# The last feature stage of a four-layer graph network: chunk by chunk in split single-pass products, or in one full-precision pass over all tiles

**Profiler page.** The page is one execution under the profiler, slowest core; times in us unless marked ns, Lnnn a source line. Parts: engine busy times, 40 slices in busy tenths (PEclk is TensorE's granted clock), DMA queues, the critical chain, the costliest instruction groups (busy, mean ns, idle before and its releaser), DMA issues.

```text
span 3352.2 us, 60968 instructions
## 1 busy us (share of the span) xinstructions
PE 3165.9 (94%) x20577; PEld 2979.1 (89%) x20577; DVE 2146.2 (64%) x3917; ACT 1319.1 (39%) x2473; POOL 917.5 (27%) x969
## 2 busy tenths in 40 slices
PE   6998999999998999999998999999998988899998
PEld 6886778888887989999997999999997887899997
DVE  7898556667687631116877720126778866499998
ACT  1354233333323121114445511114446530488885
POOL 1103634454545320004545500004546400000000
PEclk9999999999998999999998999999999989899997
DMA  3134344323222353337776653337777610400001
GB/s 83 46 96 133 112 134 103 77 61 109 56 51 68 85 159 102 104 88 238 243 242 217 205 151 95 104 94 244 240 235 234 201 70 3 82 23 15 21 17 47
DMA packets 166617, 392.60 MB, mean 117 GB/s; under 512 B 34819, under 2 KB 103984, under 8 KB 166410
## 3 DMA queue, kind: packets, MB, share of 16 engines
q0 software_dynamic: 47200, 173.39, 17.2%
q1 hardware_dynamic: 81726, 153.75, 16.3%
q10 hardware_dynamic: 37484, 62.75, 6.1%
HBM read 290.42 MB, written 99.38 MB: 116 GB/s over the span
## 4 chain that ended last, share of the span: by engine, by line
PE 73%; DVE 13%; issue 5%; ACT 4%; DMA 2%; SPq 1%; DVEq 1%; ACTq 0%; POOL 0%; POOLq 0%
PE bank L776 10%; PE bank L2023 10%; PE bank L2025 10%; PE bank L2024 10%; PE bank L1065 6%; PE bank L1879 4%; PE bank L798 4%; PE bank L1949 4%; DVE arena L856 3%; PE bank L1085 3%; PE bank L870 3%; PE bank L887 2%; PE bank L2108 2%; DVE arena L862 2%; DMA arena<-y_late,idx_slot 1%
## 5 line engine op out<-in xcount | busy, mean ns | idle before, releaser
L2023 PE MATMUL bank<-w_hi,xT_hi 128*125 128x384 f32 x1920 | 651.0, 339 | 0.0
L2025 PE MATMUL bank<-w_hi,xT_lo 128*125 128x384 f32 x1920 | 649.4, 338 | 0.0
L2024 PE MATMUL bank<-w_lo,xT_hi 128*125 128x384 f32 x1920 | 649.4, 338 | 0.0
L1681 ACT COPY arena<-bank 125x384 f32<-125x384 f32 x320 | 153.7, 480 | 794.4 <-PE bank L2025 767.1
L932 POOL DMA_INDIRECT arena<-y_early,edges x204 | 229.7, 1126 | 837.6 <-DMA y_late<-arena 321.4
L1006 DVE SCALAR_TENSOR_TENSOR row_lo<-arena,edges,row_hi 128x768 fp32r<-128x768 f32 x300 | 304.0, 1013 | 123.9 <-ACT row_hi L975 84.1
L2486 DVE CAST w_hi<-w_raw 128x2304 fp32r<-128x2304 f32 x35 | 48.0, 1373 | 518.3 <-PE bank L2025 512.1
L850 ACT ACTIVATE arena<-arena,low 125x1250 f32<-125x1250 f32 x170 | 227.7, 1340 | 330.4 <-DVE low L862 330.4
L2023 PEld LDWEIGHTS bank<-w_hi,xT_hi 128*125 128x125 f32 x1920 | 357.2, 186 | 0.0
L2024 PEld LDWEIGHTS bank<-w_lo,xT_hi 128*125 128x125 f32 x1920 | 356.9, 186 | 0.1
L2025 PEld LDWEIGHTS bank<-w_hi,xT_lo 128*125 128x125 f32 x1920 | 356.8, 186 | 0.1
(11 more groups left out here) (378 smaller groups left out, 6495.1 us busy)
## 6 DMA issues: line engine op xcount, KB each, us to landing
y_early<-arena SPq DMA_DIRECT2D x200, 180.0 KB
w_raw<-in_L_gnn_W_dram ACTq DMA_DIRECT2D x30, 1152.0 KB, 6.4
arena<-own_mask_d SPq DMA_DIRECT2D x50, 585.9 KB
y_late<-arena SPq DMA_DIRECT2D x120, 180.0 KB
h_d<-arena ACTq DMA_DIRECT2D x40, 250.0 KB
arena<-in_L_gnn_W_dram SPq DMA_DIRECT2D x5, 1536.0 KB, 10.5
arena<-h_d ACTq DMA_DIRECT2D x30, 250.0 KB
arena<-s_d SPq DMA_DIRECT2D x11, 585.9 KB
```

The source lines that it names most:

```text
L2023: pe.matmul(b, xT_hi[:, k, v], w_hi[:, h, k], start=(k == 0), stop=False)
L2024: pe.matmul(b, xT_hi[:, k, v], w_lo[:, h, k], start=False, stop=False)
L2025: ins = pe.matmul(b, xT_lo[:, k, v], w_hi[:, h, k], start=False, stop=(k == KD - 1))
```

**Starting point.**

| | us |
|---|---|
| median of 3 runs (3338.81 to 3344.88) | 3341.98 |
| the profiled execution | 3353.95 |
| its span in the trace | 3352.2 |

**Reference program.**

```python
def _gcn(x, W, b, row, col, ew):          # third layer, used twice
    x = x @ W
    ...
    agg = jax.ops.segment_sum(norm[:, None] * x[row], col, num_segments=n)
    return agg + (dinv * dinv)[:, None] * x + b
...
# fourth layer: H = 12 heads of 64 features, one 64 x 64 weight for all heads
hv = h.reshape(n, H, DIN)
ft = jnp.einsum('nhd,od->nho', hv, W)
a1 = jnp.sum(ft * attn_l, axis=-1)
a2 = jnp.sum(ft * attn_r, axis=-1)
e = jax.nn.leaky_relu(a1[src] + a2[dst], negative_slope=NEG_SLOPE)
...                                        # softmax over the edges of a node
agg = jax.ops.segment_sum(alpha[:, :, None] * ft[src], dst, num_segments=n)
res = jnp.einsum('nhd,od->nho', hv, W_res)
out = jax.nn.relu((agg + res).reshape(n, H * DOUT))
...
x = _layernorm(x + _L2_gnn_ref(...))
x = _layernorm(x + _L3_gnn_ref(...))
```

**Modification.** The barrier between the statistics and the feature products goes. Tiles are centered one at a time, turned one at a time (two ahead), split into a high and a low part (the high part in the rounded single-pass format, the low part what is left), and each of a tile's six chunks is multiplied in three single-pass products of 260 columns: features, residuals and logits together. ScalarE evicts four chunks of a tile and VectorE two, with 260 columns each, to a tile of their own (`fr`); GpSimd makes the split weights and takes the logits out of `fr`. The weights are turned within the second graph product, and the mask is loaded without a barrier before it.

```diff
@@ -243,6 +243,19 @@
         w2_hi = [placed(f"w2_hi{i}", o + W2C, KC0, D) for i, o in enumerate(W2_SET)]
         wide_hi = [placed(f"wide_hi{t}", 2 * node + t * D, D)[0:P] for t in range(NT)]
         wide_lo = [placed(f"wide_lo{t}", t * D, D)[0:P] for t in range(NT)]
+        FW = 260
+        FR = KD * FW
+        FIRST_FR = 4
+        fr_end = fixed + NT * N + (NT - FIRST_FR) * FR
+        X3_LO1 = -(-(fr_end + 2 * N + 512 + 8 * KD) // 16) * 16
+        x3_at = x2_at + KG2 * D
+        w3x_at = x3_at + 3 * XB
+        x3_hi = [placed(f"x3_hi{i}", x3_at + i * XB, KD, P) for i in range(2)]
+        x3_lo = [placed("x3_lo0", x3_at + 2 * XB, KD, P), placed("x3_lo1", X3_LO1, KD, P)]
+        w3x_hi = placed("w3x_hi", w3x_at, KD, FW)
+        w3x_lo = placed("w3x_lo", w3x_at + -(-FR // 16) * 16, KD, FW)
+        assert w3x_at + -(-FR // 16) * 16 + FR <= fixed and X3_LO1 + XB <= fixed + REST
+        tiles_hi, tiles_lo = [x2_hi, x3_hi], [x2_lo, x3_lo]
         arena = sb("arena", [128, fixed + REST])
 
...
@@ -354,23 +367,25 @@
         b2_row = cut(at + 3 * D, D, parts=P)
         x_slot = cut(at + 4 * D, 2, D, parts=P)
 
-        res3 = cut(rest + NT * N, NT, D, parts=P)
+        assert fixed == rest
+        fr = [cut(t * FR if t < FIRST_FR else rest + NT * N + (t - FIRST_FR) * FR, KD, FW, parts=P) for t in range(NT)]
+        al3 = cut(FIRST_FR * FR, 2, NT, H3, parts=P)
+        alT3 = [iota_row[0:NT, 0:H3 // 2 * P].rearrange("p (i n) -> p i n", n=P),
+                cut(FIRST_FR * FR + 2 * NT * H3, H3 // 2, P, parts=NT)]
+        assert FIRST_FR * FR + 2 * NT * H3 + H3 // 2 * P <= node
         score3 = cut(2 * node, 4, N, parts=P)
         turned3 = cut(2 * node + 4 * N, 2, NT, P, parts=P)
         assert 6 * N <= KD * N
-        al3 = cut(rest + NT * N + node, 2, NT, H3, parts=P)
-        at = rest + NT * N + node + 2 * NT * H3
-        att3 = cut(at, KD, 2, 2)
-        logit3 = cut(at + 4 * KD, KD, 2, 2)
         ENDS = NT - 3
-        w3 = cut(rest + NT * N + node + 2 * NT * H3 + 2 * D, 2, 128)
-        w3T = cut(rest + NT * N + node + 2 * NT * H3 + 2 * D + 256, 2, 128)
-
-        s_row3 = cut(rest + NT * N + node + 2 * NT * H3, 2, N, parts=P)
-        s_low3 = cut(rest + NT * N + node + 2 * NT * H3 + 2 * N, 2, N, parts=P)
-        alT3 = [iota_row[0:NT, 0:H3 // 2 * P].rearrange("p (i n) -> p i n", n=P),
-                cut(rest + NT * N + node + 2 * NT * H3 + 4 * N, H3 // 2, P, parts=NT)]
-        assert NT * N + node + 2 * NT * H3 + 4 * N + H3 // 2 * P <= REST
+        s_row3 = cut(fr_end, 2, N, parts=P)
+        s_low3 = [cut(fr_end + 2 * N, N, parts=P), edges[0:P, 0:N]]
+        assert fr_end + 3 * N <= fixed + REST and N <= 9 * EP
+        at = fr_end + 2 * N
+        w3 = cut(at, 2, 128)
+        w3T = cut(at + 256, 2 * 128)
+        att3 = cut(at + 512, KD, 2, 2)
+        logit3 = cut(at + 512 + 4 * KD, KD, 4)
+        assert at + 512 + 8 * KD <= X3_LO1
         s_row_low = iota_row[0:P, 0:N]
         low = sb("low", [P, 4])
...
@@ -564,13 +580,21 @@
             v = slice(tiles[0], tiles[-1] + 1)
             dve.tensor_scalar(rstd[:, v], moments[:, v, 1], EPS, None, op0=ALU.add).then_inc(sqrt_in, 1)
 
-        def dve_scale(dve, chain, t, to, tiles):
+        def dve_root(dve, chain, tiles):
 
             v = slice(tiles[0], tiles[-1] + 1)
             dve.wait_ge(sqrt_done, tick("sqrt_dve"))
             chain(dve.reciprocal(rstd[:, v], rstd[:, v]))
+
+        def dve_center(dve, t, to, d):
+
+            dve.tensor_scalar(to[:, d], t[:, d], moments[:, d, 0:1], rstd[:, d:d + 1], op0=ALU.subtract, op1=ALU.mult).then_inc(ln_done, 1)
+
+        def dve_scale(dve, chain, t, to, tiles):
+
+            dve_root(dve, chain, tiles)
             for d in tiles:
-                dve.tensor_scalar(to[:, d], t[:, d], moments[:, d, 0:1], rstd[:, d:d + 1], op0=ALU.subtract, op1=ALU.mult).then_inc(ln_done, 1)
+                dve_center(dve, t, to, d)
 
         def dve_norm(dve, chain, t, to):
 
...
@@ -584,30 +608,33 @@
 
         FRONT_BANKS = [2, 3, 6, 7]
         ADJ_PARTS = [(0, 2), (2, 3), (5, NT - 5)]
-
-        def pe_front_turn(pe, n):
-
-            pe.wait_ge(ln_done, NT + n + 1)
-            pe.wait_ge(turned_low, 4 * NT + 2 * n)
+        F_BANKS = [6, 7, 0, 1, 2, 3]
+        F_DVE = (2, 5)
+        AHEAD = 5
+
+        def pe_front_turn(pe, n, c=0):
+
+            pe.wait_ge(ln_done, (1 + c) * NT + n + 1)
+            pe.wait_ge(turned_low, (4 + 2 * c) * NT + 2 * n)
             for b, (k0, nk) in enumerate(TURNS):
                 for k in range(nk):
                     ins = pe.transpose(bank[4 + b][:, k * P:(k + 1) * P], node_b[:, n, (k0 + k) * 128:(k0 + k + 1) * 128], ident[0:P, 0:P])
                 ins.then_inc(row_turned, 1)
 
-        def act_front_high(act, n):
+        def act_front_high(act, n, c=0):
 
             if n >= 2:
-                act.wait_ge(t_made, n - 1)
+                act.wait_ge(*((f_made, KD * (n - 1)) if c else (t_made, n - 1)))
             for b, (k, nk) in enumerate(TURNS):
-                act.wait_ge(row_turned, 4 * NT + 2 * n + b + 1)
-                act.copy(x2_hi[n % 2][:, k:k + nk], bank[4 + b][:, 0:nk * P].rearrange("p (k n) -> p k n", k=nk)).then_inc(turned_high, 1)
-
-        def dve_front_low(dve, n):
+                act.wait_ge(row_turned, (4 + 2 * c) * NT + 2 * n + b + 1)
+                act.copy(tiles_hi[c][n % 2][:, k:k + nk], bank[4 + b][:, 0:nk * P].rearrange("p (k n) -> p k n", k=nk)).then_inc(turned_high, 1)
+
+        def dve_front_low(dve, n, c=0):
 
             for b, (k, nk) in enumerate(TURNS):
                 v = (slice(None), slice(k, k + nk))
-                dve.wait_ge(turned_high, 4 * NT + 2 * n + b + 1)
-                dve.tensor_tensor(x2_lo[n % 2][v], bank[4 + b][:, 0:nk * P].rearrange("p (k n) -> p k n", k=nk), x2_hi[n % 2][v].bitcast(F32),
+                dve.wait_ge(turned_high, (4 + 2 * c) * NT + 2 * n + b + 1)
+                dve.tensor_tensor(tiles_lo[c][n % 2][v], bank[4 + b][:, 0:nk * P].rearrange("p (k n) -> p k n", k=nk), tiles_hi[c][n % 2][v].bitcast(F32),
                                   op=ALU.subtract).then_inc(turned_low, 1)
...
@@ -1273,7 +1300,6 @@
             for i, w in enumerate((a["L3_gnn_W"], a["L3_gnn_W_res"])):
                 for q in range(2):
                     sp.dma_start(w3[q * C3:(q + 1) * C3, i, q * C3:(q + 1) * C3], w).then_inc(w3_loaded, 16)
-            next_phase(sp)
             for lo, hi in ROWS:
                 sp.dma_start(mask[lo:hi], mask_d.rearrange("(n p) s -> p n s", p=P)[lo:hi]).then_inc(mask_loaded, 16)
             next_phase(sp)
@@ -1480,7 +1506,18 @@
             next_phase(pool)
             pool.memset(att3, 0.0).then_inc(w3_cleared, 1)
             pool.memset(w3, 0.0).then_inc(w3_cleared, 1)
-            next_phase(pool)
+            pool.wait_ge(w3T_ready, 2)
+            step(pool.tensor_copy(w3x_hi[:, :, 0:256], w3T.unsqueeze(1).to_broadcast([128, KD, 256])))
+            step(pool.tensor_copy(w3x_hi[:, :, 256:FW], logit3))
+            step.mark(pool.tensor_tensor(w3x_lo[:, :, 0:256], w3T.unsqueeze(1).to_broadcast([128, KD, 256]), w3x_hi[:, :, 0:256].bitcast(F32), op=ALU.subtract))
+            step.mark(pool.tensor_tensor(w3x_lo[:, :, 256:FW], logit3, w3x_hi[:, :, 256:FW].bitcast(F32), op=ALU.subtract))
+            step.wait()
+            pool.drain().then_inc(w3T_ready, 1)
+            for n in range(NT):
+                pool.wait_ge(r_taken, (KD - len(F_DVE)) * (n + 1))
+                pool.wait_ge(f_taken, len(F_DVE) * (n + 1))
+                pool.tensor_copy(al3[:, 0, n].rearrange("p (k q) -> p k q", q=2), fr[n][:, :, 256:258])
+                pool.tensor_scalar(al3[:, 1, n].rearrange("p (k q) -> p k q", q=2), fr[n][:, :, 258:FW], SLOPE - 1.0, None, op0=ALU.mult)
             next_phase(pool)
...
@@ -1770,19 +1807,20 @@
                 act.copy(own_hi[1][:, d], agg1[:, d]).then_inc(feature_high, 1)
             next_phase(act)
             act_turn(act, "turn_act", zT, KG2)
-            act_sqrt(act, "sqrt_act", rstd[:, 0:6])
-            act_sqrt(act, "sqrt_act", rstd[:, 6:NT])
-            next_phase(act)
-            act_turn(act, "turn_act", xT, KD)
             act.wait_ge(w3_turned, 1)
-            act.copy(logit3.rearrange("p k i q -> p (k i q)"), bank[7][:, 0:4 * KD]).then_inc(w3T_ready, 1)
-            act.copy(w3T.rearrange("p a b -> p (a b)"), bank[6][:, 0:256]).then_inc(w3T_ready, 1)
+            act.copy(logit3.rearrange("p k q -> p (k q)"), bank[7][:, 0:4 * KD]).then_inc(w3T_ready, 1)
+            act.copy(w3T, bank[6][:, 0:256]).then_inc(w3T_ready, 1)
+            act_sqrt(act, "sqrt_act", rstd[:, 0:AHEAD])
+            act_front_high(act, 0, 1)
+            act_front_high(act, 1, 1)
+            act_sqrt(act, "sqrt_act", rstd[:, AHEAD:NT])
             for n in range(NT):
-                for g in range(3):
-                    q = 3 * n + g
-                    act.wait_ge(f_made, q + 1)
```

(108 more changed lines are left out.)

**Predicted.** Nothing was taken to bound the stage for long. Dropping the barrier and turning pass (about 15 us), with tile cycles of 4.2 us, put the end at 2884.5 against 2897.8, some 14 us off: 3328 us, range 3318 to 3337.

**Outcome.** Change in run time: -0.37%.

| | before | after |
|---|---|---|
| median, us (19 runs each) | 3344.88 | 3333.35 |
| lowest to highest, us | 3336.93 to 3387.42 | 3325.03 to 3339.99 |
| the profiled execution, us | 3353.95 | 3331.2 |
| its span, us | 3352.2 | 3329.4 |

The ratio is 0.9963, with a 95% interval of 0.9953 to 0.9972: 12.4 us off the median by the ratio (9 to 16), 11.5 by the two medians. 3328 us, a range of 3318 to 3337 and a gain of 14 us were forecast, counted from the 3341.98 us of the first three runs of the kernel before; with 19 runs its median is 2.9 us higher. The gain is clear of the noise, and 14 us lies within its interval.

The account below looks back on a forecast made before the run.

Parts of the forecast that it names:

- The cycle of a tile: Feature products: turn to low part 2.3 us, VectorE's copy 0.42, twelve products 1.4; some 4.2 us with hand-overs, eight cycles.
- The start of the products: First feature product at 2845.5 us, after VectorE's last statistics, a centering and two subtractions for tile 0's low part.
- The products: Per tile, 18 single-pass products of 260 columns cost 2.1 us, replacing 12 slow ones; TensorE won't keep that pace.
- The clock held in the gaps: In the product loop the clock should stay at 1.00, as with TensorE busy 8.72 of 13.00 us.
- The rival: Clock halves in the product loop's gaps: cycle near 6 us, end about 2899, time 3343 us; no chance of its own.
- The drop of the clock ahead of the first tile: At the start of the feature products, a clock sagged in the wait before would add about 1 us.
- The forecast's own sum: End of the feature products at 2884.5 us against 2897.8 before, stated as some 14 us off.
- The logits on GpSimd and the earlier mask transfer: Behind the products: GpSimd's logit copies replace VectorE's, about even; the mask transfer starts earlier and costs nothing.

**Why the prediction was right, and where a size was off.**

The kernel got 12.4 us faster by the ratio of times (9 to 16), where 14 were forecast. The cause, read in the stage that was changed, is the order. From the start of the second graph product to the turning of the logits the kernel before takes 86.4 and 86.1 us in two profiles, the changed one 72.4 and 73.6, and a kernel with the new order but the old products (plain float32, 256 columns and 4 for the logits) 73.1. So going tile by tile without the barrier brings the whole 13 us of the stage; that kernel's time is 0.9963 of the time before (0.9940 to 0.9986), as the changed kernel's was (0.9963).

The single-pass products bring nothing on top there, and the sum shows why. TensorE's own work per tile falls from 4.55 to 3.04 us (the cycle with its wait taken away), 15.1 us for ten tiles. But 9.3 us go to a new wait, eight times 1.2 us; the first product starts 4.3 us later behind the start of the graph product (32.1 against 27.8 us), since TensorE waits for the low part of tile 0; and tile 0's products run 0.5 to 1.5 us longer. What is left is 0 to 1 us (the two profiles differ from the 73.1 by 0.7 less and 0.5 more).

Two things stay open. Run beside the kernel with the new order and the old products, the changed kernel was 5.8 us faster (about 1 to 10), and no profile shows where, so the faster products may still be worth a few us of the whole. And what each part of the order brings was not taken apart beyond one step: with the barrier and the centering put back the stage was 6.6 us longer.

Point by point:

- **The cycle of a tile, forecast at 4.2 us, was 4.23.** The forecast held that VectorE makes the low part of tile n+2 before it copies chunk 2 of tile n, and that chunk 2 of tile n+1 needs that bank. The trace has eight waits of about 1.2 us for that copy, 9.3 us in all. With VectorE's copies moved ahead of the low part, and nothing else changed, the cycle fell to 3.04 us and the stage from 72.4 to 63.9. That proves the cause of the wait.
- **The start of the products, forecast 32.7 us behind the start of the graph product, came at 32.1, in both profiles.** Before the change it was some 46. With the barrier and the centering of all tiles put back ahead of the first turning, and the products left split, it was 38.5, and the stage 79.0 us.
- **The products were not counted as a gain, and were none in the stage.** In the changed kernel they take about as long as the plain ones before (39.6 us, with eight turns of a tile among them, against 40.0), though TensorE is busy only 30.0 us of it. With the split undone and the logits left among the 260 columns, and so no low part to wait for, the stage took 61.0 us and the kernel 0.9917 of the time before (0.9888 to 0.9946), clearly less than the changed kernel's 0.9963 (0.9953 to 0.9972).
- **The clock held in the gaps, as forecast.** The rival was a drop to half in them. From 2845.0 to 2880.0 us TensorE was granted 1.00, the higher level of 2.4 GHz, with a wait of 1.2 us in each of eight cycles; in the other profile of this kernel 1.00 from 2842.0 to 2877.0.
- **The drop of the clock ahead of the first tile was mis-sized.** About 1 us was allowed for it. Behind the wait of 3.77 us for the low part of tile 0 TensorE was granted 0.50 of full speed, the lower level of 1.2 GHz, from 2839.0 to 2842.0 us. The turn of tile 1 took 1.48 us and tile 0's products 2.86, in another profile 1.48 and 3.90; at the full clock, and with VectorE's copies first, a turn takes 0.64 and a tile's products 2.40. That is 1.3 to 2.3 us. The products had started 0.6 us ahead of the forecast, so the two misses partly cancel, and that the end came so close is in part luck. The forecast's own sum gave 13.3 us off (2884.5 against 2897.8) and was stated as some 14.
- **The logits on GpSimd and the earlier mask transfer cost nothing that the chain of waits shows**, as forecast: from the last product to the turning of the logits it is 1.1 us, before 1.4, and no wait for the mask, whose transfer is issued at 2810.9 us in place of 2847.4, stands in the chain of the stage.

What paid, then, was hidden in the change and only partly taken. Putting the logits into the 256-column product saves 1.27 us per tile (a cycle of 3.28 us with 260 columns against 4.55 with 256 and 4), and the order lets it show; the split saves another 0.24 (3.28 to 3.04) once VectorE copies first, 2.4 us for ten tiles and less than the start that it delays: with the copies first the stage took 63.9 us, with the split undone 61.0. The Trainium skill, in "FP8 and Floating Point Precision", TensorE Precision Notes, says that a true FP32 product makes four passes through the array. The trace agrees: 0.44 us for a plain product of 260 columns against 0.12 for a single-pass one. The three single-pass products of the split together take 0.36 us, so the split could save no more than 0.08 us of 0.44 a chunk; it saved 0.04 (0.24 a tile).

The Trainium skill, in "Perfetto Trace Analysis", Optimization Strategy, takes the same gap repeating on the engine that should be busy as a sign that room for the next tile may be short. The trace agrees, with 1.2 us eight times at the same bank; yet the bank was short only because its copy stood behind other work on VectorE.

**What to carry to other kernels.**

When a tile loop is pipelined, follow each PSUM bank to the instruction that frees it, and read what stands ahead of that instruction on its engine: here the order of two steps in VectorE's loop was worth 8.5 us of the stage. Take a change apart before crediting its most visible part; in the stage the order alone gave what order and faster products gave together. And where a change is worth a few tenths of a per cent, measure the stage between two marks in the trace, for the time of the whole kernel spreads by as much, and in more than one profile: two of the same kernel differ by 1.2 us. Where stage and time disagree, as they do here by some us, say so.

**What the runs showed of the hardware that was not expected.**

An execution starts this stage anywhere between 2802.0 and 2815.2 us, though the work ahead is the same in all eight profiles.

Behind its wait of 3.77 us for the low part of tile 0 TensorE starts slowly: a product every 0.21 us, later every 0.12. In 2835.1 to 2839.0 us, busy 0.48 us of 3.90, it was still granted 0.98 of full speed; then 0.50 (the lower level, 1.2 GHz) from 2839.0 to 2842.0, and 1.00 (2.4 GHz) from 2843.7 on. How long this lasts differs between two profiles of one kernel: in the other one 0.50 was granted from 2835.0 to 2841.0, and tile 0's 18 products took 3.90 us, not 2.86, nearly all of the difference between the two stages (72.4 and 73.6 us). The eight waits of 1.2 us in the loop behind it had no such effect. Where nothing waits for low parts, in the run with the new order and the old products, TensorE was busy all of 2833.0 to 2845.0 us at 1.00. Before the change the pass of turning had the same slow start: behind 7.4 us without work (2840.0 to 2847.4) TensorE was granted 0.50 from 2847.4 to 2852.0 us. So a part of what the order gains is probably the clock; no run takes it apart.
